# Four rows instead of three for the second layer's expert quads, and its sums one row later

**Trace summary.** How to read it: one execution, slowest core, us unless ns; L and a number is a source line. 1 busy time by engine, 2 the same in 40 slices (tenths; PEclk the granted TensorE clock), 3 DMA queues, 4 the chain that set the end, 5 groups by cost and what they waited for, 6 DMA issues and landing times. The chain is left out here.

```text
span 2256.3 us, 41502 instructions
## 1 busy us (share of the span) xinstructions
PE 1667.6 (74%) x14712; PEld 970.8 (43%) x14712; DVE 1446.2 (64%) x2712; ACT 1049.1 (46%) x2312; POOL 939.9 (42%) x1022
## 2 busy tenths in 40 slices
PE   2747887779898896787777777414789997976873
PEld 1623443446666563343443344301234455754331
DVE  4487787748567577778687675325965654433763
ACT  3325444544655545545545545311355554533553
POOL 2114778742223225455355454430067711102776
PEclk8568999989999998888898897755578898988675
DMA  9812313244645643424434432334022256665433
GB/s 258 236 40 72 96 59 97 81 139 138 187 147 165 179 127 93 118 87 113 118 98 114 118 94 67 97 127 153 17 67 76 73 160 199 207 196 150 112 103 92
DMA packets 259654, 274.57 MB, mean 122 GB/s; under 512 B 29452, under 2 KB 221116, under 8 KB 256284
## 3 DMA queue, kind: packets, MB, share of 16 engines
q1 hardware_dynamic: 194896, 199.22, 30.0%
q0 software_dynamic: 21984, 51.94, 7.8%
q10 hardware_dynamic: 42572, 20.76, 3.3%
HBM read 163.88 MB, written 105.58 MB: 119 GB/s over the span
## 5 line engine op out<-in xcount | busy, mean ns | idle before, releaser
L1112 DVE TENSOR_REDUCE row_max_first<-bank_first 128x1 f32<-128x512 f32 (+3 forms) x704 | 399.0, 631 | 54.8 <-PE bank_first L617 52.4
L828 ACT ACTIVATE probs_first<-bank_first 128x512 f32<-128x512 f32 x640 | 336.6, 616 | 95.3 <-PE bank_first L668 62.0
L1983 DVE TENSOR_REDUCE row_max_second<-bank_second 128x1 f32<-128x512 f32 (+3 forms) x352 | 203.6, 633 | 129.3 <-PE bank_second L1707 128.8
L612 PE MATMUL bank_first<-k_first,q_first 64*128 64x128 bf16 (+3 forms) x1024 | 141.3, 327 | 85.9 <-DVE row_max_first L1112 54.3
L1917 POOL DMA_INDIRECT expert_in<-normed_second,slot_id_second x128 | 124.1, 969 | 167.8 <-DVE expert_id_second L2071 126.4
L640 PE MATMUL bank_first<-q_first,k_first 64*128 64x512 bf16 (+3 forms) x1024 | 138.7, 334 | 74.7 <-ACT probs_first L828 35.5
L1851 ACT ACTIVATE probs_second<-bank_second 128x512 f32<-128x512 f32 x320 | 167.3, 620 | 51.5 <-PE bank_second L1758 51.4
L696 PE MATMUL out_first<-probs_first,v_first 128*32 128x512 f32 (+3 forms) x2048 | 168.4, 473 | 3.7 <-ACT probs_first L828 3.7
L1933 POOL DMA_INDIRECT late_second<-expert_out,slot_id_second x128 | 127.9, 999 | 50.6 <-issue 39.1
L970 POOL DMA_INDIRECT expert_in<-normed_first,slot_id_first x128 | 128.3, 1003 | 40.7 <-issue 39.1
L1029 POOL DMA_INDIRECT late_first<-expert_out,slot_id_first x128 | 126.1, 985 | 40.6 <-issue 39.7
(11 more groups left out here) (296 smaller groups left out, 3654.9 us busy)
## 6 DMA issues: line engine op xcount, KB each, us to landing
normed_second<-in_moe_w SPq DMA_DIRECT2D x144, 192.0 KB, 2.8
normed_first<-in_moe_w SPq DMA_DIRECT2D x136, 192.0 KB, 2.9
qk_first<-parts_first SPq DMA_DIRECT2D x32, 384.0 KB, 3.6
q_first<-qk_first SPq DMA_DIRECT2D x96, 128.0 KB
k_first<-qk_first SPq DMA_DIRECT2D x96, 128.0 KB
expert_in<-zeros_first ACTq DMA_DIRECT2D x16, 640.0 KB, 3.9
normed_second<-expert_in SPq DMA_DIRECT2D x36, 256.0 KB, 3.1
expert_out<-late_second POOLq DMA_DIRECT2D x36, 256.0 KB, 3.8
```

The source lines that it names most:

```text
L612: pe.matmul(dst[half][:, c, 0:(i + 1) * P], q[rows, j0 + c, i * P:(i + 1) * P], k[rows, j0 + c, 0:(i + 1) * P], start=(c == 0), stop=False)
L828: act.activation(probs[:, (5 * g + u) % UNITS, half, :], back[use].tile[:], ACT.Exp).then_inc(back[use].taken, 1)
L1112: dve.tensor_reduce(row_max[:, i, h0:h0 + heads], src[:, :, 0:(i + 1) * P], AX.X, ALU.max)\
L1983: dve.tensor_reduce(row_max[:, i, h0:h0 + heads], src[:, :, 0:(i + 1) * P], AX.X, ALU.max)\
```

**Timings so far.**

| what | value |
|---|---|
| median of 3 runs | 2256.69 us (2253.95 to 2256.87) |
| the profiled execution | 2258.17 us, span 2256.3 us, granted TensorE clock 0.824 |
| PE busy over the span | 1667.6 us (74%) |
| DVE, ACT, POOL busy | 1446.2, 1049.1, 939.9 us |
| 1850 to 1900 us: PE, DVE, POOL busy, of 50 us | 38.61, 21.75, 5.66 us; DMA share 0.69, 205 GB/s |
| 2100 to 2150 us: PE, DVE, POOL busy, of 50 us | 42.93, 37.55, 36.43 us; DMA share 0.42, 114 GB/s |

**Reference program.**

```python
# attention: 8 heads, 3 dims of q and k, 16 of v, causal softmax over 512 tokens
scores = einsum('bhtd,bhsd->bhts', q3, k3) * scale + q_on_dir[..., :, None] * k_on_dir[..., None, :]
attn = softmax(where(causal, scores, -inf)); s = (attn @ v) @ Wo.T
# experts: 16, top 2 of a softmax over router logits, capacity 1.25
w, idx = top_k(softmax(xf @ router_w), 2)
h = silu(xe @ gate_w[e]) * (xe @ up_w[e]);  out = (h @ down_w[e]) * w    # xe: the tokens of expert e
combined = zeros.at[dispatch].add(out)
x = x + s * silu(combined)
```

**Change tried.** The quads' rows are 9 to 12 instead of 9 to 11, so nine quads stand beside each row's attention instead of twelve. The sums begin beside row 13 instead of row 12. By the formula `15 * (r - from) // (17 - from)`, rows 12 to 16 took three sequences each before; now rows 13 to 16 take 3, 4, 4 and 4. The last sequence's sums stand alone after row 16, as before. No instruction is added or removed.

```diff
-EXTRAS2 = (2, 9, 12)
+EXTRAS2 = (2, 9, 13)
```

**Effect.** The kernel needs nearly the same time, 0.45% more.

| | median | runs | ratio to before, 95% interval |
|---|---|---|---|
| before | 2254.16 us | 5, 2252.69 to 2256.87 | |
| changed | 2267.46 us | 5, 2265.61 to 2275.18 | 1.0045 [1.0025, 1.0065] |

The change made the kernel slower by 13.3 us by the medians, 10.1 us by the ratio, 5.6 to 14.7 us by its interval. The profiled execution of the changed kernel is the fastest of its five (2265.61 us, span 2263.8 us), only 7.5 us over the span of before. What its trace explains is therefore the small end of the loss; a second trace further down shows the large end.

The account below looks back on a forecast made before the run. The prediction took TensorE, with pauses for weights, to bound the quads and GpSimd's gathers the part behind: 2256.7 + 20 - 9 = about 2268 us. It predicted 2267 us, 8 times in 10 between 2254 and 2279.

Parts of the forecast that it names:

- That TensorE sets the pace among the quads, with pauses for weights: Quads' rows 9 to 11: TensorE was taken as the limit over 234.2 us, with 33.1 us of waits for expert weights.
- The price of the row, 26.6 us: Quads' stage: one attention row moved ahead of its end costs 26.6 us, the length of the scatter row before the quads.
- That 7 us are won back from PE's pauses for weights: Quads' stage: with nine quads to a row, weight loads get more time each, which gives back 7 us.
- The 20 us forecast: End of the quads: moves later by about 20 us, from a 26.6 us row with 7 us given back.
- That the gathers are the limit behind the quads and leave about 9 us to gain: Behind the quads: 128 gathers take 173.3 us; 7.3 us of waits and slower issue can go, at most 13 us.
- the part behind the last gather: End of the kernel: the tail after the last gather, 11 us, was to stay unchanged.
- The floor of 160 us: Gathers behind the quads: each at 0.947 us with 0.30 us of issue, a least time of 160 us.
- The other side: Quads' stage: weight loads bind, the row fills PE's pauses, the end hardly moves; near 2245 us; chance of faster 0.12.
- The forecast's base: Whole kernel: the time before the change from which the forecast's sum started, 2256.7 us.

**Why the prediction was right, and where it was not.**

The forecast was 2267 us, slower, from a quads' stage that ends about 20 us later and sums that take back about 9 us. It started from 2256.7 us, so it was a loss of some 11 us. The kernel took 2267.5 us where it took 2254.2 before, a loss of 13.3 us by the medians and 10.1 us by the ratio.

**The main cause.** The change puts one more attention row in front of the end of the quads, and the gathers of the sums wait for that end. Ahead of it the row costs TensorE 22.3 us more of work and the stage 14.6 us in one profiled execution, 22.7 us in the longest of twelve others. Behind it, GpSimd's 128 indirect gathers set the pace, and the same row taken away there was worth only 9.5 and 7.5 us. What shows it: with half the gathers left out, the row was worth 25.0 us in this stage (166.9 to 141.9 us), and the changed order had the lower median of the two, 2226.0 against 2232.3 us, though their intervals overlap.

**That TensorE sets the pace among the quads, with pauses for weights: right as a sum, incomplete as a path.** TensorE was busy 197.6 of 234.2 us before, and 35.7 us of the remainder were waits for expert weights. But 38.7% of the chain of waits, followed back from the end of this stage, was SyncE reading expert numbers and issuing the weight loads (22.1% after the change), and with half the loads left out the stage took 203.7 us. TensorE and the issuing of loads limit it in turn. Issuing and transfer were not taken apart by any run.

**The price of the row, 26.6 us, taken from a row among the scatters: too high.** That row has 25.4 us of PE's work at a granted clock of 0.81. Among the quads the clock is 0.88 to 0.97, that is, nearer to the 2.4 GHz level of PE's two, and the same row added 22.3 us. That the clock makes the difference is argued, not shown: with half the weight loads left out the clock was 0.97 and 0.98 and the row still added 22.9 us of work, and with half the gathers left out it added 18.5 us at 0.92 and 0.94. Put among the scatters instead, with the quads twelve to a row and one row later, it did cost 26.8 us, and the whole kernel was 1.0% slower (2284.4 us against 2260.7).

**That 7 us are won back from PE's pauses for weights: right in one execution, not in another.** They fell from 35.7 to 27.7 us in the first profile of the changed kernel and to 35.1 in a second. With half the weight loads left out, in one execution of each order, the pauses were 12 us in either and the row cost 23.7 us, which fits a row that had partly been hidden in these pauses. The 20 us forecast, from a row too dear and pauses that vary, stands between the 14.6 and 22.7 us measured at the end of the last quads' row; counted to the first gather it is 11.3 and 19.5 us.

**That the gathers are the limit behind the quads and leave about 9 us to gain: right in size, in part by luck.** They ran for 166.2 us instead of 173.3, all waits for the sums gone, and 91.7% of the chain that ends the kernel became gathers and their issue; in a second profile it was 167.5 us, 1.3 us of waits for the sums, and 68.5%. So the gathers themselves gave 7.1 and 5.8 us. Another 3.3 and 3.2 us came from a term that the forecast didn't have, a shorter gap between the last quads' row and the first gather (3.5 us instead of 6.8), and the part behind the last gather, which was to stay, grew by 0.9 and 1.5 us. The shorter gap goes with nine quads to a row: it was 3.5 to 4.9 us in the four profiles of that order and 6.3 to 7.5 us in the four with twelve. The floor of 160 us was a little low: the duration is 0.944 us in the median with 0.30 us of issue in most cases, but some take up to 1.35 us and some issues up to 2.3. The forecast did make the limit harder than it was: before the change only 40% of that chain were gathers and their issue, and half the gathers shortened the stage by 23.9 us, after which GpSimd waited 69.2 us for the sums. The attention and the gathers were close to balance there, and with a row less beside them the gathers were left as the limit.

**The other side, that the fourth row fills PE's pauses almost wholly (2245 us): wrong.** At most 8.0 of 35.7 us were filled.

**How exact the hit is.** A second comparison, of 12 runs with 17, gave 9.5 us (4.1 to 13.6) where the first gave 13.3 (5.6 to 14.7). Single executions of the changed kernel lie between 2260 and 2281 us. The forecast's base, 2256.7 us, was 2.5 us above the 2254.2 that the comparison gave. The traces account for 5.1 us of loss (14.6 - 9.5) behind the last row of scatters in the shorter of two profiled executions, and 15.2 us (22.7 - 7.5) in the longest; that the medians hit 2267.5 to half a microsecond is luck.

**What to carry to other kernels.**

By what this case shows, work that is laid beside two stages in turn should lie beside the one that is bound by another engine. The attention rows are TensorE's work: beside the quads, which are TensorE's as well, a row cost 15 to 23 us, and beside the gathers, which are GpSimd's, taking one away returned only 8 to 10 us. Before moving a boundary between stages, compare the price of one row in each from the chain and the idle time there, and look whether the later stage's floor (here 128 gathers at 1.25 us, 160 us) leaves anything to gain.

If the gathers were to get faster, the sign of this very change could turn, as the medians did with half of them: such a schedule constant has to be tried again after every change of what bounds a stage. The Trainium skill, page "Perfetto Trace Analysis", section "DMA Optimizations", says that balancing DMAs over the engines that can issue them may help when the generating of descriptors is the bottleneck. By the traces the gathers and their issue are the limit here (91.7% and 68.5% of the chain in two profiles), but no run shows what spreading would bring, or whether another engine could issue these indirect gathers.

**What the runs showed that was not expected.**

The waits of PE for the same weight loads varied between executions of the same order by 7.4 us (27.7, 28.8 and 35.1 us in three profiles of the nine-to-a-row order, one of them with half the gathers), but only by 2.2 us in the twelve-to-a-row order (35.7, 33.5 and 35.4 us). The last two numbers are from the run with half the gathers and the one with the quads a row later. Why, no run here shows.

In the quads' rows the chain of waits ran through SyncE's reading of expert numbers and issuing of weight loads more than through the transfers: 38.7% against 8.7% before the change. The 36.8 to 38.7% in three profiles with all weights and twelve quads to a row became 22.1 to 31.3% in three with nine. A change that makes these issues cheaper was not tried.

Halving the weight loads of the quads left a third of the pauses (11.8 of 35.7 us), while the DMA share fell only from 0.68 to 0.55; the granted clock of PE rose from 0.92 to 0.97, and PE's busy time for the same work fell from 197.6 to 190.8 us.
